# First attention: exponentials kept in PSUM and scaled on the way to SBUF; keys rotated before the residual

## The chip, the cores and the metric

One Trainium2 chip, all 8 cores, each of which runs the same program on its own half of one batch element. A core has TensorE (matrix products, out of SBUF into PSUM), VectorE, ScalarE, GpSimd (which reads and writes SBUF only) and DMA queues; engines run on their own and meet at semaphores. The metric is the device time of one execution on the slowest core, in microseconds (us), lower is better.

## The reference, cut to what matters

```python
def _L0_xattn_ref(teacher_logits, teacher_features, Wq, bq, Wk, bk):
    query = jnp.einsum('bnc,dc->bnd', teacher_features, Wq) + bq
    key = jnp.einsum('bnc,dc->bnd', teacher_features, Wk) + bk
    energy = jnp.einsum('bnd,bmd->bnm', query, key)
    attention = jax.nn.softmax(energy, axis=-1)
    return jnp.einsum('bln,bmn->blm', teacher_logits, attention)
...
x = x + _L0_xattn_ref(_layernorm(x), ctx_1024, ...)
x = x + _L0_ffn_ref(_layernorm(x), ...)     # h = gelu(x @ w1 + b1); (h @ w2 + b2) * sigmoid(router)
x = x + _L1_xattn_ref(_layernorm(x), ctx_1024, pos, pos, Wq, Wkv, Wout, bout)   # 32 heads of 16, rotary keys and queries
x = x + _L1_ffn_ref(_layernorm(x), weight, bias)                               # ternary weights
```

x is (4, 512, 512), the context (4, 512, 256). All of it is float32. Products are made of rounded halves: each operand is split into a high part (float32r) and the rest, and TensorE adds three products (high by high, high by rest, rest by high). So nearly every operand is copied (high part) and subtracted (rest) by ScalarE, VectorE or GpSimd first.

## The kernel before

A core has 256 tokens of x (two tiles of 128, `x[:, i, :]`) and the 512 rows of the context of its batch element (four tiles). The instructions of each engine stand in its queue in the order in which they are written, and it waits at semaphores. PSUM has 8 banks of 128x512; `psum_plan` gives every use of a bank its number, `group` waits till it is filled, `wait_read` and `wait_bank` till it has been read. All lines are those of the profile.

The stages that the change touches:

- **First attention.** TensorE makes the energies E of four context tiles in banks 2 to 5. VectorE takes the row maxima (line 895). ScalarE writes exp(E - max) from PSUM into the SBUF tensor `att`, with the row sums in `rsum` (line 687), and the bank is free. VectorE makes the reciprocals of the sums (line 905), and scales `att` in place in SBUF (line 910, `att_done`). Between them VectorE writes the layer norm's `xn` of the two token tiles (line 878), from SBUF to SBUF. ScalarE then copies the second attention's raw keys (banks 6, 7, 0, 1) into `kr` (line 691).
- **Transposes and product.** TensorE transposes `xn` (line 432) into banks 6 and 7, then `att` (line 441, 16 transposes, each waits for its tile of `att`) into banks 2 to 5, and multiplies (line 382). ScalarE and VectorE make the halves `xth`, `xtl`, `atth`, `attl`.
- **GpSimd meanwhile** splits the second attention's value weights, `wkvh` and `wkvl` (lines 1077, 1079), and the first chunk of the layer weights, `w1h` and `w1l` (lines 1168, 1170), from SBUF to SBUF.
- **Behind the product.** VectorE adds it to x (line 926) and makes the second layer norm; GpSimd makes its inverse roots (line 1065), adds `xn` to `x` (line 1176, the residual of the hidden layer, `x_res`), rotates the four key tiles `kr` (lines 1091 twice, 1096, 1099 for each) and stages them by four heads, `kstg` (`key_stage(q)`: lines 1106, 1107, 1109). TensorE needs each key stage for `key_stack(q)` (line 500, transposes), and these stand in its queue between parts of the hidden layer: hidden 0 to 3, second(0), hidden 4 and 5, key_stack(0), second(1, 0), key_stack(1), second(1, 1), key_stack(2), hidden 6, key_stack(3), hidden 7 and so on.
- **VectorE in the hidden layer** makes, in this order: the rest `w1l` of chunk 1 (line 919), the router, b2 times the router added to x (line 951, waits for `x_res`), `split_hidden(0)` (lines 958, 960, twice each), `w2l` 0 (line 923), `w1l` 2, `split_hidden(1)`, `w2l` 1 and 2, `w1l` 3, `split_hidden(2)`, a memset of `qst` (line 972), `w1l` of the query weights, `w2l` 3.

## Time and profile before

| | us |
|---|---|
| three runs, median (lowest to highest) | 208.72 (207.77 to 210.35) |
| profiled execution, span of its slowest core (6) | 215.5 |
| same execution, slowest core of the other die (2) | 206.6 |
| page of core 6: PE, DVE, ACT, POOL busy | 189.0, 150.3, 116.8, 116.6 |
| TensorE's waits for `att` (line 910), core 2 | 7.4 |
| TensorE's wait for `w2l` (line 923), core 2 | 6.1 |
| TensorE's waits for `kstg` (line 1109), core 2 | 4.8 |

PE is TensorE's products, PEld its weight loads, DVE is VectorE, ACT ScalarE, POOL GpSimd. The spans are those of one profiled execution, in which the cores of one die had a lower clock of TensorE; so its slowest core is above the median of the runs, and the rows below are those of core 2, of the die whose clock was not lowered. The granted clock is given as a share of the full 2.4 GHz.

### The profile page before, as it was taken

The numbers are of one execution on the slowest core, as the hardware profiler recorded it, in microseconds if no ns is written. First come the engines' busy times: TensorE is split into PE (matmuls) and PEld (weight loads), VectorE is DVE, ScalarE is ACT, GpSimd is POOL, SyncE is SP. The second block draws the span as 40 slices with busy tenths as digits, with TensorE's granted clock in tenths as the row PEclk, the third lists the DMA queues.
The fourth block names the chain that finished last, engine by engine and source line by source line (L and its number), as shares of the span: only waits on it lengthen the run. The fifth ranks groups of instructions, "written<-read, shape, count | busy, mean of one in ns | idle before, by whom it ended". The sixth has DMA issues, their size and how long they took to land.

```text
span 215.5 us, 3861 instructions; the slowest of 8 cores (204.6 to 215.5 us)
## 1 busy us (share of the span) xinstructions
PE 189.0 (88%) x1386; PEld 156.5 (73%) x1386; DVE 150.3 (70%) x241; ACT 116.8 (54%) x232; POOL 116.6 (54%) x183
## 2 busy tenths in 40 slices
PE   8689339999937999399999979999999999999784
PEld 5468138879936898299887766887878888768573
DVE  2789994679999998942242798678777787743362
ACT  3257316145875029223723787878777787767400
POOL 3335950189999999993042877566654740003020
PEclk9789856888875888757888888888888888888999
DMA  5999100097441050310005300000000000000002
GB/s 135 297 307 344 53 0 3 9 298 278 158 155 79 2 195 0 134 64 0 0 0 198 97 0 1 4 1 4 2 5 2 4 1 4 1 4 5 0 0 97
DMA packets 4210, 15.85 MB, mean 74 GB/s; under 512 B 480, under 2 KB 1248, under 8 KB 2784
## 3 DMA queue, kind: packets, MB, share of 16 engines
q1 hardware_dynamic: 4192, 15.62, 21.9%
q8 instruction: 11, 0.18, 0.3%
q14 instruction: 7, 0.06, 0.1%
HBM read 15.02 MB, written 0.52 MB: 72 GB/s over the span
## 4 chain that ended last, share of the span: by engine, by line
PE 55%; POOL 22%; DVE 12%; ACT 5%; DMA 2%; issue 2%; SPq 0%; POOLq 0%; ACTq 0%; DVEq 0%
PE banks L382 20%; PE banks L618 9%; PE banks L607 9%; PE banks L585 9%; POOL kstg L1109 5%; POOL rbuf L1091 5%; POOL kr L1099 4%; DVE att L910 4%; POOL kr L1096 3%; DMA wqk<-in_wqk 2%; POOL kstg L1107 2%; POOL kstg L1106 2%; PE banks L441 2%; PE banks L500 2%; PE banks L591 1%
## 5 line engine op out<-in xcount | busy, mean ns | idle before, releaser
L1008 DVE TENSOR_REDUCE nmx<-banks 128x1 f32<-128x512 f32 x64 | 42.4, 688 | 15.1 <-PE banks L585 14.7
L804 ACT ACTIVATE wt<-banks 128x512 f32<-128x512 f32 x64 | 36.6, 597 | 5.1 <-PE banks L607 4.1
L607 PE MATMUL banks<-qst,kst 128*128 128x256 f32 x128 | 30.6, 332 | 0.5 <-ACT wt L804 0.4
L585 PE MATMUL banks<-kst,qst 128*128 128x512 f32 x64 | 30.6, 489 | 0.0
L607 PEld LDWEIGHTS banks<-qst,kst 128*128 128x128 f32 x128 | 23.7, 218 | 5.3 <-ACT wt L804 2.7
L1065 POOL TENSOR_TENSOR rstd<-veps,small_sb 128x1 f32<-128x1 f32 x8 | 4.4, 553 | 33.5 <-DVE veps L870 33.5
L382 PE MATMUL banks<-x2h,w1h 128*128 128x256 f32 x64 | 20.5, 320 | 0.0
L618 PE MATMUL banks<-wt,va 128*17 128x128 f32 x512 | 19.7, 303 | 0.5 <-ACT wt L804 0.5
L382 PE MATMUL banks<-x2l,w1h 128*128 128x256 f32 x64 | 20.1, 315 | 0.0
L382 PE MATMUL banks<-x2h,w1l 128*128 128x256 f32 x64 | 20.1, 315 | 0.0
L382 PE MATMUL banks<-w2h,gh 128*128 128x512 f32 x32 | 15.0, 468 | 4.7 <-ACT w2h L699 4.7
L733 ACT ACTIVATE g<-banks,small_sb 128x256 f32<-128x256 f32 x16 | 6.7, 472 | 22.3 <-PE banks L382 22.2
L1151 POOL TENSOR_SCALAR nms<-nmx 128x4 fp32r<-128x4 f32 x16 | 3.2, 198 | 28.6 <-DVE nmx L1008 28.6
L585 PEld LDWEIGHTS banks<-kst,qst 128*128 128x128 f32 x64 | 13.5, 213 | 4.4 <-issue 3.1
L618 PEld LDWEIGHTS banks<-wt,va 128*17 128x17 f32 x512 | 14.4, 105 | 3.1 <-issue 1.2
L382 PEld LDWEIGHTS banks<-x2h,w1h 128*128 128x128 f32 x64 | 14.8, 231 | 0.4 <-issue 0.3
L382 PEld LDWEIGHTS banks<-x2l,w1h 128*128 128x128 f32 x64 | 14.8, 232 | 0.0
L382 PEld LDWEIGHTS banks<-x2h,w1l 128*128 128x128 f32 x64 | 14.8, 231 | 0.0
L1109 POOL TENSOR_TENSOR kstg<-kr,kstg 128x256 fp32r<-128x256 f32 x8 | 14.3, 1789 | 0.7
L382 PE MATMUL banks<-w2l,gh 128*128 128x512 f32 x32 | 14.5, 452 | 0.0
L382 PE MATMUL banks<-w2h,gl 128*128 128x512 f32 x32 | 14.4, 452 | 0.0
L1106 POOL TENSOR_SCALAR kstg<-kr 128x256 fp32r<-128x256 f32 x8 | 7.8, 976 | 11.8 <-PE banks L500 11.7
(181 smaller groups left out, 477.0 us busy)
## 6 DMA issues: line engine op xcount, KB each, us to landing
w1r<-in_w SPq DMA_DIRECT2D x4, 1024.0 KB, 12.5
w2r<-in_w SPq DMA_DIRECT2D x4, 1024.0 KB, 8.3
wkv<-in_wkv SPq DMA_DIRECT2D x2, 512.0 KB, 7.4
w1r<-in_l_wq SPq DMA_DIRECT2D x1, 1024.0 KB, 5.2
w2r<-in_l_wout SPq DMA_DIRECT2D x1, 1024.0 KB, 4.9
w2r<-in_l_wt SPq DMA_DIRECT2D x1, 1024.0 KB, 4.9
ct<-in_ctx SPq DMA_DIRECT2D x2, 256.0 KB, 4.2
x<-in_x SPq DMA_DIRECT2D x1, 512.0 KB, 6.9
```

The source lines that it names most:

```text
L382: mm = pe.matmul(dst, a_, b_, start=(first and n == 0), stop=(last and n == len(terms) - 1))
L585: pe.matmul(wait_bank(pe, "M", (u, n)), qst[:, u % RING, n // 2, n % 2, :], kst[:, 2 * q + n // 2, :], start=True, stop=True).then_inc(fil ...
L607: mm = pe.matmul(bank[number % SCORE_BANKS][:, pr * 2 * P:(pr + 1) * 2 * P], kst[:, 2 * q + pr, cols(n)], qst[:, u % RING, pr].rearrange(" ...
L618: mm = pe.matmul(bank[4][32 * h:32 * h + HD + 1, cols(u % 4)], va[:, k, 4 * q + h, :], wt[:, (CT * u + k) % WT_RING, cols(h)], start=(k == ...
L733: last = act.activation(g[:, c % 2, f % FPC, :], src[:, j * N:(j + 1) * N], ACT.Gelu_apprx_tanh, bias=b1[:, f:f + 1])
L804: act.activation(wt[:, number % WT_RING, :], bank[number % SCORE_BANKS], ACT.Exp, scale=float(HD) ** -0.5).then_inc(exp_done, 1)
L910: dve.tensor_scalar(att[:, i, :], att[:, i, :], rrec[:, i:i + 1], None, ALU.mult).then_inc(att_done, 1)
L1008: dve.tensor_reduce(nmx[:, u, n:n + 1], group(dve, "M", (u, n)), AX.X, ALU.max, negate=True).then_inc(emptied("M", (u, n)), 1)
L1091: last = pool.tensor_tensor(r2[:, :, :, e], z2[:, :, :, 1 - e], sind[:, i, :, e].unsqueeze(1).to_broadcast([P, H, 2 * HALF]), ALU.mult)
L1099: pool.tensor_tensor(kr[:, i, :], kr[:, i, :], rbuf[:, 0, :], ALU.add).then_inc(k_rope, 1)
L1106: pool.tensor_scalar(sv[:, :, :, 1, :], src, 1.0, 0.0, ALU.mult, ALU.add)
L1109: pool.tensor_tensor(sv[:, :, :, 2, :], src, f32(sv[:, :, :, 0, :]), ALU.subtract).then_inc(kst_done, 1)
```

## The change

The exponentials are written back to their PSUM bank (`e_exp` counts them). VectorE scales tiles 0 to 2 and ScalarE tile 3 from PSUM into `att`, which frees the bank; TensorE waits for the banks' readers where it waited for `att_done`. In VectorE's queue the two writes of `xn` stand between and behind the scalings. GpSimd rotates the four key tiles before it adds the residual, and VectorE's b2 additions move from before `split_hidden(0)` to before `split_hidden(2)`.

```diff
--- before.py
+++ after.py
@@ -52,6 +52,7 @@
 LEAD = 3
 WARM_UP = 10
 KEEP_UP = 6
+ATT_DVE = 3
 
 
 SM_IDENT, SM_B1 = 0, P
@@ -269,8 +270,8 @@
         const_set, ident_round, warm_set, zeros_set = (sem(n) for n in ("const_set", "ident_round", "warm_set", "zeros_set"))
         wqk_hi, wqk_lo, ctx_hi, ctx_lo, wkv_hi, wkv_lo = (sem(n) for n in ("wqk_hi", "wqk_lo", "ctx_hi", "ctx_lo", "wkv_hi", "wkv_lo"))
         ln_stats, ln_aggr, ln_eps, ln_rstd, ln_xn = (sem("ln_" + n) for n in ("stats", "aggr", "eps", "rstd", "xn"))
-        qk_hi, e_max, e_rec, att_done, xt_hi, at_hi, x2_hi, av_zero = (sem(n) for n in (
-            "qk_hi", "e_max", "e_rec", "att_done", "xt_hi", "at_hi", "x2_hi", "av_zero"))
+        qk_hi, e_max, e_exp, e_rec, xt_hi, at_hi, x2_hi, av_zero = (sem(n) for n in (
+            "qk_hi", "e_max", "e_exp", "e_rec", "xt_hi", "at_hi", "x2_hi", "av_zero"))
         z_done, z_exp, z_den, router_done, x_res, x_b2 = (sem(n) for n in ("z_done", "z_exp", "z_den", "router_done", "x_res", "x_b2"))
         w1_first_hi, w1_first_lo, w1_his, w1_los, w2_his, w2_los, wout_lo = (sem(n) for n in ("w1_first_hi", "w1_first_lo", "w1_his", "w1_los", "w2_his", "w2_los", "wout_lo"))
         gelu_done, g_hi, g_lo, f2_chunk = (sem(n) for n in ("gelu_done", "g_hi", "g_lo", "f2_chunk"))
@@ -437,7 +438,7 @@
             for k in range(CT):
                 dst = wait_bank(pe, "AT", k)
                 for i in range(CT):
-                    pe.wait_ge(att_done, i + 1)
+                    wait_read(pe, "E", i)
                     tr = pe.transpose(dst[:, cols(i)], att[:, i, cols(k)], ident)
                 tr.then_inc(filled("AT", k), 1)
 
@@ -684,8 +685,12 @@
             act.activation(warm[:, 2:3], minus_half, ACT.Exp)
             for i in range(CT):
                 act.wait_ge(e_max, i + 1)
-                act.activation(att[:, i, :], group(act, "E", i), ACT.Exp, bias=nmax[:, i:i + 1],
-                               accum_out=rsum[:, i:i + 1]).then_inc(emptied("E", i), 1)
+                e = group(act, "E", i)
+                act.activation(e, e, ACT.Exp, bias=nmax[:, i:i + 1], accum_out=rsum[:, i:i + 1]).then_inc(e_exp, 1)
+            for i in range(ATT_DVE, CT):
+                act.wait_ge(e_rec, i + 1)
+                act.wait_ge(e_exp, i + 1)
+                act.activation(att[:, i, :], bank[PLAN["E", i][0]], ACT.Identity, scale=rrec[:, i:i + 1]).then_inc(emptied("E", i), 1)
 
             def key_copy(i):
                 act.activation(kr[:, i, :], group(act, "KP", i), ACT.Copy).then_inc(emptied("KP", i), 1)
@@ -899,15 +904,23 @@
                     ln_stats_of(0, 1)
                 elif i == 2:
                     ln_variance(0, 1)
+            def row_scale(i):
+                dve.wait_ge(e_exp, i + 1)
+                dve.reciprocal(rrec[:, i:i + 1], rsum[:, i:i + 1]).then_inc(e_rec, 1)
+
+            def normalise(i):
+                dve.wait_ge(e_rec, i + 1)
+                dve.tensor_scalar(att[:, i, :], bank[PLAN["E", i][0]], rrec[:, i:i + 1], None, ALU.mult).then_inc(emptied("E", i), 1)
+
+            row_scale(0)
+            row_scale(1)
+            normalise(0)
+            normalise(1)
             ln_apply(0, 0)
-            for i in range(CT):
-                wait_read(dve, "E", i)
-                dve.reciprocal(rrec[:, i:i + 1], rsum[:, i:i + 1]).then_inc(e_rec, 1)
-                if i == 0:
-                    ln_apply(0, 1)
-            for i in range(CT):
-                dve.wait_ge(e_rec, i + 1)
-                dve.tensor_scalar(att[:, i, :], att[:, i, :], rrec[:, i:i + 1], None, ALU.mult).then_inc(att_done, 1)
+            row_scale(2)
+            row_scale(3)
+            normalise(2)
+            ln_apply(0, 1)
             for i in range(T):
                 rest_tokens("XT", i, xtl, xth, xt_hi)
             for k in range(CT):
@@ -944,11 +957,6 @@
             dve.tensor_scalar(den[:], ez[:], 1.0, None, ALU.add).then_inc(z_den, 1)
             dve.wait_ge(z_den, 1)
             dve.reciprocal(router[:], den[:]).then_inc(router_done, 1)
-            dve.wait_ge(router_done, 1)
-            dve.wait_ge(ld["b2"], 16)
-            for i in range(T):
-                dve.wait_ge(x_res, i + 1)
-                dve.scalar_tensor_tensor(x[:, i, :], b2[:], router[:, i:i + 1], x[:, i, :], ALU.mult, ALU.add).then_inc(x_b2, 1)
 
             def split_hidden(c):
                 for p in (2 * c, 2 * c + 1):
@@ -966,6 +974,11 @@
             w2_rest(1)
             w2_rest(2)
             w1_rest(3)
+            dve.wait_ge(router_done, 1)
+            dve.wait_ge(ld["b2"], 16)
+            for i in range(T):
+                dve.wait_ge(x_res, i + 1)
+                dve.scalar_tensor_tensor(x[:, i, :], b2[:], router[:, i:i + 1], x[:, i, :], ALU.mult, ALU.add).then_inc(x_b2, 1)
             split_hidden(2)
 
             group(dve, "F1", 5)
@@ -1171,12 +1184,12 @@
             for i in range(T):
                 inverse_root(1, i)
 
+            pool.wait_ge(tables, 2)
+            for i in range(CT):
+                rotate_keys(i)
             for i in range(T):
                 pool.wait_ge(ln_xn, T + i + 1)
                 pool.tensor_tensor(x[:, i, :], x[:, i, :], xn[:, i, :], ALU.add).then_inc(x_res, 1)
-            pool.wait_ge(tables, 2)
-            for i in range(CT):
-                rotate_keys(i)
             pool.wait_ge(k_rope, CT)
             for q in range(QUADS - 1):
                 key_stage(q)
```

The queue of VectorE behind the last row maximum of the first attention, before (L905 the reciprocals, L910 the scalings, L878 the normalised tokens, L884 the rest of their transposes):

```order
L878 TENSOR_SCALAR xn<-x,mv,rstd 128x512 [waits ln_rstd]
L905 RECIPROCAL rrec<-rsum 128x1 [waits bank_free2]
L878 TENSOR_SCALAR xn<-x,mv,rstd 128x512 [waits ln_rstd]
L905 RECIPROCAL rrec<-rsum 128x1 [waits bank_free3]
L905 RECIPROCAL rrec<-rsum 128x1 [waits bank_free4]
L905 RECIPROCAL rrec<-rsum 128x1 [waits bank_free5]
L910 TENSOR_SCALAR att<-att,rrec 128x512 [waits e_rec] x4
L884 TENSOR_TENSOR xtl<-banks,xth 128x4x128 [waits xt_hi] x2
L915 TENSOR_TENSOR attl<-banks,atth 128x512 [waits at_hi] x4
```

and after the change (L909, L913, L883, L889):

```order
L909 RECIPROCAL rrec<-rsum 128x1 [waits e_exp] x2
L913 TENSOR_SCALAR att<-banks,rrec 128x512 [waits e_rec] x2
L883 TENSOR_SCALAR xn<-x,mv,rstd 128x512 [waits ln_rstd]
L909 RECIPROCAL rrec<-rsum 128x1 [waits e_exp] x2
L913 TENSOR_SCALAR att<-banks,rrec 128x512 [waits e_rec]
L883 TENSOR_SCALAR xn<-x,mv,rstd 128x512 [waits ln_rstd]
L889 TENSOR_TENSOR xtl<-banks,xth 128x4x128 [waits xt_hi] x2
```

Two scalings now stand ahead of the first `xn`, the third ahead of the second `xn`, and they read banks, not `att`.

ScalarE at the same place, from its last exponential on (L691 and L696 are the copies of the raw keys), before:

```order
L687 ACTIVATE att,rsum<-banks,nmax 128x512 [waits bank_ready5,e_max]
L691 ACTIVATE kr<-banks 128x512 [waits bank_ready6]
L691 ACTIVATE kr<-banks 128x512 [waits bank_ready7]
L691 ACTIVATE kr<-banks 128x512 [waits bank_ready0]
L691 ACTIVATE kr<-banks 128x512 [waits bank_ready1]
L707 ACTIVATE xth<-banks 128x4x128 [waits bank_ready6]
```

and after:

```order
L689 ACTIVATE banks,rsum<-banks,nmax 128x512 [waits bank_ready5,e_max]
L693 ACTIVATE att<-banks,rrec 128x512 [waits e_exp,e_rec]
L696 ACTIVATE kr<-banks 128x512 [waits bank_ready6]
L696 ACTIVATE kr<-banks 128x512 [waits bank_ready7]
L696 ACTIVATE kr<-banks 128x512 [waits bank_ready0]
L696 ACTIVATE kr<-banks 128x512 [waits bank_ready1]
L712 ACTIVATE xth<-banks 128x4x128 [waits bank_ready6]
```

One scaling, which waits for a reciprocal of VectorE, stands ahead of the key copies.

GpSimd from the inverse roots of the second layer norm to the first key stage, before (L1176 the residual; the rotation of the second and third tile is left out):

```order
L1065 TENSOR_TENSOR rstd<-veps,small_sb 128x1 [waits ln_eps] x2
L1176 TENSOR_TENSOR x<-x,xn 128x512 [waits ln_xn] x2
L1091 TENSOR_TENSOR rbuf<-kr,sind 128x256 [waits bank_free6,tables]
L1091 TENSOR_TENSOR rbuf<-kr,sind 128x256
L1096 TENSOR_TENSOR kr<-kr,cosd 128x512 [waits k_sin]
L1099 TENSOR_TENSOR kr<-kr,rbuf 128x512 [waits k_cos]
...
L1091 TENSOR_TENSOR rbuf<-kr,sind 128x256 [waits k_rope,bank_free1]
L1091 TENSOR_TENSOR rbuf<-kr,sind 128x256
L1096 TENSOR_TENSOR kr<-kr,cosd 128x512 [waits k_sin]
L1099 TENSOR_TENSOR kr<-kr,rbuf 128x512 [waits k_cos]
L1106 TENSOR_SCALAR kstg<-kr 128x16x16 [waits k_rope]
```

and after (L1192 the residual):

```order
L1078 TENSOR_TENSOR rstd<-veps,small_sb 128x1 [waits ln_eps] x2
L1104 TENSOR_TENSOR rbuf<-kr,sind 128x256 [waits bank_free6,tables]
L1104 TENSOR_TENSOR rbuf<-kr,sind 128x256
L1109 TENSOR_TENSOR kr<-kr,cosd 128x512 [waits k_sin]
L1112 TENSOR_TENSOR kr<-kr,rbuf 128x512 [waits k_cos]
...
L1104 TENSOR_TENSOR rbuf<-kr,sind 128x256 [waits k_rope,bank_free1]
L1104 TENSOR_TENSOR rbuf<-kr,sind 128x256
L1109 TENSOR_TENSOR kr<-kr,cosd 128x512 [waits k_sin]
L1112 TENSOR_TENSOR kr<-kr,rbuf 128x512 [waits k_cos]
L1192 TENSOR_TENSOR x<-x,xn 128x512 [waits ln_xn] x2
L1119 TENSOR_SCALAR kstg<-kr 128x16x16 [waits k_rope]
```

The two residual additions moved from ahead of the 16 instructions of the rotation to behind them; the first key stage stands behind both in either kernel.

## Rows read from the trace of the kernel before

**Rows 1.** Cores of the profiled execution: span, mean granted TensorE clock.
```profile
core 2: 206.6 us, clock 0.934
...
core 6: 215.5 us, clock 0.807
```

**Rows 2.** Chain that ended last, core 2: start us, us, what.
```profile
21.89 8.99 DVE att L910 x3
...
30.93 3.43 PE banks L441 x14
```

**Rows 3.** VectorE's timeline, core 2: start us, us, engine, line, operation, out<-in, count.
```profile
19.97 0.54 DVE L878 TENSOR_SCALAR xn<-x,mv,rstd 128x512 f32<-128x512 f32 x1
...
21.82 9.46 DVE L910 TENSOR_SCALAR att<-att,rrec 128x512 f32<-128x512 f32 x4
```

**Rows 4.** GpSimd's timeline over the same stretch, core 2.
```profile
20.07 1.36 POOL L1077 TENSOR_SCALAR wkvh<-wkv 128x1024 fp32r<-128x1024 f32 x1
21.51 2.41 POOL L1079 TENSOR_TENSOR wkvl<-wkv,wkvh 128x1024 fp32r<-128x1024 f32 x1
23.89 2.07 POOL L1168 TENSOR_SCALAR w1h<-w1r 128x2048 fp32r<-128x2048 f32 x1
26.05 4.54 POOL L1170 TENSOR_TENSOR w1l<-w1r,w1h 128x2048 fp32r<-128x2048 f32 x1
```

**Rows 5.** Line 910, core 2: ns min/median/max, first and last start.
```profile
L910 DVE TENSOR_SCALAR att<-att,rrec x4: 474/2256/4708, 21.8 to 30.8; 128x512 f32<-128x512 f32 x4
```

**Rows 6.** ScalarE's timeline behind the last exponential, core 2.
```profile
20.77 2.05 ACT L691 ACTIVATE kr<-banks 128x512 f32<-128x512 f32 x4
```

**Rows 7.** Timeline of both engines around the residual, core 2.
```profile
44.44 0.55 POOL L1065 TENSOR_TENSOR rstd<-veps,small_sb 128x1 f32<-128x1 f32 x1 [1.67 <-DVE veps L870]
...
44.96 1.28 POOL L1176 TENSOR_TENSOR x<-x,xn 128x512 f32<-128x512 f32 x1
45.03 1.49 DVE L878 TENSOR_SCALAR xn<-x,mv,rstd 128x512 f32<-128x512 f32 x1 [0.67 <-POOL rstd L1065]
...
46.60 1.29 POOL L1176 TENSOR_TENSOR x<-x,xn 128x512 f32<-128x512 f32 x1 [0.36 <-DVE xn L878]
...
47.84 2.13 POOL L1091 TENSOR_TENSOR rbuf<-kr,sind 128x256 f32<-128x256 f32 x2
47.90 0.69 DVE L884 TENSOR_TENSOR x2l<-banks,x2h 128x512 fp32r<-128x512 f32 x1 [0.78 <-ACT x2h L707]
```

**Rows 8.** Timeline of both engines in the rotation of the keys, core 2.
```profile
62.70 1.59 POOL L1096 TENSOR_TENSOR kr<-kr,cosd 128x512 f32<-128x512 f32 x1
63.09 3.35 DVE L923 TENSOR_TENSOR w2l<-w2r,w2h 128x2048 fp32r<-128x2048 f32 x1
64.38 3.20 POOL L1099 TENSOR_TENSOR kr<-kr,rbuf 128x512 f32<-128x512 f32 x1
```

**Rows 9.** Timeline of the engines at the third key stage, core 2.
```profile
82.11 1.92 ACT L695 ACTIVATE w1h<-w1r 128x2048 fp32r<-128x2048 f32 x1
...
84.89 0.77 DVE L960 TENSOR_TENSOR gl<-g,gh 128x512 fp32r<-128x512 f32 x1
...
86.01 6.64 POOL L1109 TENSOR_TENSOR kstg<-kr,kstg 128x256 fp32r<-128x256 f32 x1
...
86.46 3.47 DVE L972 MEMSET qst<- 128x4096 f32 x1 [0.80 <-issue]
89.86 2.22 DVE L919 TENSOR_TENSOR w1l<-w1r,w1h 128x2048 fp32r<-128x2048 f32 x1
```

**Rows 10.** Busy us (instructions) by stretch, granted clock; core 2 twice, core 7 twice.
```profile
33.70:37.10 3.40, 3.40 (x11) 2.77 (x10) 1.70 (x3) 2.85 (x3) 0.00 (x0) 0.50 0.00 0
...
91.70:98.50 6.80, 5.79 (x30) 5.79 (x31) 3.10 (x2) 1.10 (x2) 5.95 (x7) 0.50 0.13 51
...
30.00:33.40 3.40, 3.33 (x15) 3.12 (x16) 3.07 (x7) 1.80 (x3) 0.00 (x0) 0.50 0.02 5
33.40:36.80 3.40, 3.40 (x16) 2.78 (x16) 1.30 (x2) 2.40 (x2) 0.00 (x0) 1.00 0.00 0
```

## Prediction

> **What bounds the kernel now.** I read the cores first [rows 1]. The page shows core 6, whose die ran at a mean granted clock of 0.81, so I work on core 2, the slowest core of the other die: 206.6 us. The median of the three runs is 208.72 us, 2.1 us above that span; I sum against 206.6 and add 2.1. All times below are core 2's.
>
> Second, the chain of waits of core 2 [rows 2]. It leaves TensorE in two places. From 21.89 to 30.88 it lies on VectorE's scaling of `att`, and TensorE then does the transposes. From the residual at 44.96 [rows 7] on it lies on GpSimd, which rotates and stages keys, up to one 6.64 us instruction (third key stage, line 1109 [rows 9]), for which TensorE's transposes (line 500) wait.
>
> Third, the timelines of VectorE and GpSimd over the first place [rows 3, 4]. Four scalings that could take 0.47 us take 9.46 together, up to 4.71 for one [rows 3, 5]. They start with the GpSimd instructions and end just after them: wkvl ends 23.92, w1h 25.96, w1l 30.59, and the scalings end near 24.2, 26.3, 30.9. So two operations on SBUF shut each other out for whole instructions, and who starts first goes first. The third scaling sits behind w1l's 4.54 us. An operation of VectorE that reads PSUM does not wait: `x2l` takes 0.69 us with GpSimd's `rbuf` products beside it, while `xn` from SBUF takes 1.49 behind the 1.28 us residual [rows 7].
>
> **The change, part by part.** *Scaling from PSUM.* The row maxima end and VectorE is free at 19.97, as now. Two reciprocals bring it to about 20.15. The scaling from PSUM is not in the trace; from below it is the 0.47 of the SBUF form [rows 5], from above the 0.69 of `x2l`, which reads PSUM and SBUF [rows 7]. I take 0.6. Two of them, and `xn` of tile 0 asks at 21.35. GpSimd's wkvh now starts at 20.07 with nobody ahead: it lost 0.3 us behind `xn` (which ended 20.51), so 1.06 remains and it ends 21.13. wkvl starts 21.21, ahead of 21.35 (with 0.47 the two would meet; that is a 1.8 us gain more, the range's business). So `xn` 0 waits till wkvl's end, 21.21 + 2.41 = 23.6, and ends 23.9. Two reciprocals and the third scaling end 24.6. `xn` 1 asks then and finds w1h, which got the ports at 23.9 and keeps them 1.9 us: `xn` 1 ends 26.1. w1l comes after it and nobody waits for it any more. That is the point of the edit: 30.9 becomes 26.1.
>
> What now ends last? TensorE must transpose xn 0 and xn 1 first, in order. The bank for xn 0 is the one ScalarE's first key copy empties, and ScalarE first does the fourth scaling, which waits for the fourth reciprocal (24.05): 24.1 to 24.7, first copy done 25.2 (four take 2.05 [rows 6]). xn 0's transposes are done by 26.1, so this hides behind `xn` 1; with that cover gone it would cost up to 0.9. Then 4 + 16 transposes at the 0.21 us each that 14 take now (about 3.4 less the overlap of the last [rows 2]): 26.15 + 4.3 = 30.4. The products of x and attention begin at 34.0 now. **First term: 3.6 us.**
>
> *The clock there.* From 33.7 to 37.1 TensorE is at 0.50, that is 1.2 GHz: 11 matmuls pass, seven of them products that take 0.2 us longer each, 1.4 us [rows 10]. On core 7 the same transposes filled 30.0 to 33.4 (busy 3.33 of 3.40) and the clock from 33.4 on was 1.00, 2.4 GHz [rows 10]. After the change 20 transposes stand without a gap from 26.15 to 30.4, as on core 7, so I take the clock to be back when the products start. **Second term: 1.4 us** (bounds 0 and 1.7).
>
> *Keys before the residual; b2 later.* Both edits change order, not work. In the stretch from GpSimd's `rstd` at 44.44 to its third key stage it issues 26 instructions, residual included, before and after. VectorE issues the same 22 operations that need the second pair of ports up to the memset of `qst`. They alternate strictly: `w2l` 0 waits for `kr`, the next `kr` for `w2l` 0, and so on [rows 8]. So VectorE's b2 pair (2 x 0.55 of work) moves from before the first hidden split to before the third, and TensorE gets `w2l` 0 3.5 us earlier and key stage 0 1.5 us later, but the time at which both engines have done their work is the same. What goes is GpSimd's 0.36 us wait for xn 1 between the residuals (46.24 to 46.60 [rows 7]), and `xn` 1 waits for a 0.86 us `rbuf` product (half of 2.13, less a wait) instead of 1.28. VectorE's next claim moves with it, so I count 0.1. **Third term: 0.1 us.**
>
> The end of that stretch is what TensorE waits for. Now the 1109 of key stage 2 starts at 86.01. VectorE has ended its split at 85.66 and begins the memset, after which `w1l` follows at 89.86 and ends 92.08 [rows 9]; only then does 1109 finish, 0.6 later. Its own work is 0.6 to 0.7, so it loses 5.9. Counting the alternation through, VectorE's last split comes after the 25th GpSimd instruction in both kernels, the 26th is 1107, and 1109 asks about 0.5 us after the memset began. It loses the same 5.9 us, and key stage 2 is ready at 92.6 on the old scale, less the first two terms.
>
> *The clock behind it.* TensorE now idles before key stage 2 and then runs at 0.50 from 91.7 to 98.5 [rows 10], in which 24 + 8 matmuls and transposes lose about 2.8 us. After the change its work is spread otherwise: it waits for key stage 0 (until about 82.0 on the old scale), runs its second slow stretch there, where time is not short, and has only about 1.5 us of idle left before key stage 2. The loss of 2.8 then falls away wholly, or half where the clock drops for a shorter stretch. I take 2.0. **Fourth term: 2.0 us** (bounds 0 and 2.8).
>
> The stages behind (attention) keep order and work; nothing there waits for the residual. Sum: 3.6 + 1.4 + 0.1 + 2.0 = 7.1. 206.6 - 7.1 = 199.5, plus 2.1: **201.6 us**.
>
> **Rivals.**
> A, the forecast: 200 to 203.5. Chance 0.50.
>
> B, GpSimd gets one step ahead, so that its 1109 passes before the memset. For: the alternation hangs on small leads: VectorE's first router product asks about 0.2 us before GpSimd's next one, and 1109 misses now by half a microsecond. TensorE would then go from its second layer straight into key stage 2, at about 91.0 instead of 92.6 (1.6), with no drop of the clock (0.8): 201.6 - 2.4 = 199.2, to 198 if key stage 0 comes early too. Another way to it is that the memset itself doesn't hold the ports, and what 1109 lost to was the `w1l` behind it: its high half now is ready at 82.11 + 1.92 = 84.03 [rows 9], well before; after the change ScalarE does it 1.5 us later, at about the split's end, and 1109 could slip in. The Trainium skill ("SBUF — State Buffer", section "Who interferes with whom") says that a VectorE instruction with at most one SBUF input outside the two-port modes does not contend with GpSimd; by it a memset would not block, and this case's trace shows 1109 still held through it [rows 9]. Chance 0.12.
>
> C, the clock does not come back early in the first place, nor later: 3.6 + 0.1 and at most 0.7 of the rest: 204.3 to 205.0. For: on core 2 transposes from 30.9 on didn't bring it before 37.1. Against: core 7. Chance 0.20.
>
> D, GpSimd one step behind: 1107 of key stage 2 is the one caught, and 1109 then queues behind `w2l` 3 as well: 2.14 + 0.3 later, 201.6 + 2.4 = 204.0. Chance 0.09.
>
> E, slower: a PSUM source doesn't spare the ports, because the result still goes to SBUF. Then the scalings and `xn` alternate with wkvh, wkvl, w1h and w1l as now, but xn 1 is last of all: scaling 0 after 21.1, 1 after 23.6, `xn` 0 after 25.8, scaling 2 after w1l, 30.5, `xn` 1 at 30.9. The 20 transposes end at 35.2 instead of 34.0: 1.2 us slower, and no clock gain: 209.9. It decides from the point at which scaling 1 doesn't end before 21.2. Against it: `x2l` writes SBUF from PSUM and does not wait [rows 7]. Chance 0.06.
>
> Left, 0.03, something that none of these is, such as a later stage that answers to the shift.
>
> **How the numbers follow.** 2% (4.2 us, about what a measurement of this kernel can tell) is at 204.5. Faster: A 0.50, B 0.12, half of C 0.10, most of D 0.07: 0.79. Within 2%: the rest of C and D, E: 0.18. Slower by over 2%: 0.03. Range: B's end 198.0 to 205.5, just above C; E and the rest stay out.
>
> **What would show it.** Scalings (after: VectorE, `att` from `banks`) of 0.6 to 0.7 us, three of them; `xn` 1 ending near 26; TensorE's attention transposes as one piece that ends 3.6 us earlier; the granted clock at 1.00 in the products; `xn` 0 long (2.5 us) behind wkvl; ScalarE's scaling at 24.1. Then key stage 2's 1109 again at about 6.6 us beside the memset (A), about 1 (B), or 1107 that long (D); a wait of TensorE for key stage 0 of some 5 us that is not there now, and the clock behind key stage 2. Wrong would be: an `att` row of over 1 us (E), or products at 0.4 us each (C).

## The result, and the profile after

The changed kernel takes 201.42 us (median of 4 runs, 201.25 to 202.85); the kernel before took 209.53 us beside it (median of 4, 207.77 to 211.41). The ratio is 0.969, with a 95% interval of 0.964 to 0.974. Some executions of either kernel show a lower granted clock on one die or both and most of these take 6 to 12 us longer, which is why the ratio compares only runs of the same kind.

The spans and granted clocks of the cores of the kernel after:

```profile
core 0: 198.3 us, clock 0.948
...
core 2: 195.3 us, clock 0.964
...
core 7: 199.4 us, clock 0.941
```

I read core 7, the slowest, against core 2 of before (206.6 us, [rows 1]). The runs' median lies 2.0 us above its span; before it was 2.1. To compare stages I count from the end of VectorE's last row maximum (19.56 on core 7 after, 20.06 on core 2 before), by which point both kernels have done the same work. Times are read from the two timelines and are starts of the instructions named.

| from the last row maximum's end to | before | after | gained in this stretch | forecast |
|---|---|---|---|---|
| first product of x and attention | 13.95 | 10.30 | 3.65 | 3.6 |
| sum of x (VectorE) | 20.26 | 16.04 | 0.57 | 1.4 |
| transposes of key stage 2 | 72.65 | 68.35 | 0.08 | 0.1 |
| last sum of the second layer | 98.50 | 91.81 | 2.39 | 2.0 |
| end | 186.53 | 179.79 | 0.05 | 0 |

That is 6.74 us in all; the other 0.5 of the 7.2 us between the two spans is the start, where the row maxima ended that much sooner on this core.

The first place, VectorE's timeline of core 7 after (start us, us, engine, line, operation, out<-in, count):

```profile
19.67 1.41 DVE L913 TENSOR_SCALAR att<-banks,rrec 128x512 f32<-128x512 f32 x2
21.00 2.37 DVE L883 TENSOR_SCALAR xn<-x,mv,rstd 128x512 f32<-128x512 f32 x1
...
23.48 0.75 DVE L913 TENSOR_SCALAR att<-banks,rrec 128x512 f32<-128x512 f32 x1
24.14 1.26 DVE L883 TENSOR_SCALAR xn<-x,mv,rstd 128x512 f32<-128x512 f32 x1
```

GpSimd's timeline beside it:

```profile
19.58 1.06 POOL L1090 TENSOR_SCALAR wkvh<-wkv 128x1024 fp32r<-128x1024 f32 x1
20.72 2.36 POOL L1092 TENSOR_TENSOR wkvl<-wkv,wkvh 128x1024 fp32r<-128x1024 f32 x1
23.04 2.09 POOL L1181 TENSOR_SCALAR w1h<-w1r 128x2048 fp32r<-128x2048 f32 x1
25.21 4.60 POOL L1183 TENSOR_TENSOR w1l<-w1r,w1h 128x2048 fp32r<-128x2048 f32 x1
```

Where [rows 3] had one group of 9.46 us, the three scalings run 0.75 each, and the first two pass while GpSimd works on wkvh. Both `xn`, which read and write SBUF, wait: the first ends 0.3 us behind wkvl (23.08), the second 0.3 us behind w1h (25.13). w1l's 4.60 us now stand behind everything that TensorE needs. ScalarE's part, from its timeline:

```profile
23.53 0.69 ACT L693 ACTIVATE att<-banks,rrec 128x512 f32<-128x512 f32 x1 [3.15 <-DVE rrec L909]
24.12 2.05 ACT L696 ACTIVATE kr<-banks 128x512 f32<-128x512 f32 x4
```

The chain of waits of core 7 (start us, us, what), where [rows 2] had 8.99 us of `att`:

```profile
19.70 1.39 DVE att L913 x2
21.08 2.29 DVE xn L883
23.53 0.69 ACT att L693
24.22 0.50 ACT kr L696
24.85 1.94 PE banks L433 x8
26.79 3.41 PE banks L442 x16
30.21 5.38 PE banks L383 x20
...
81.21 6.66 POOL kstg L1122
```

The chain still comes to GpSimd's third key stage, and its last addition, now line 1122, still takes 6.65 us where it has 0.7 of work. The timeline there answers to [rows 9]:

```profile
79.16 1.90 ACT L700 ACTIVATE w1h<-w1r 128x2048 fp32r<-128x2048 f32 x1
...
80.09 0.77 DVE L968 TENSOR_TENSOR gl<-g,gh 128x512 fp32r<-128x512 f32 x1
...
81.21 6.65 POOL L1122 TENSOR_TENSOR kstg<-kr,kstg 128x256 fp32r<-128x256 f32 x1
81.66 3.47 DVE L985 MEMSET qst<- 128x4096 f32 x1 [0.80 <-issue]
...
85.06 2.22 DVE L932 TENSOR_TENSOR w1l<-w1r,w1h 128x2048 fp32r<-128x2048 f32 x1
```

TensorE's transposes of key stages 0 and 2, with its idle time ahead of them in brackets. Core 2 before:

```profile
80.59 0.84 PE L500 MATMUL banks<-ident_r,kstg 128*128 128x128 f32 x8 [0.38 <-issue]
...
92.71 1.25 PE L500 MATMUL banks<-ident_r,kstg 128*128 128x128 f32 x8 [4.40 <-POOL kstg L1109]
```

and core 7 after:

```profile
77.40 1.23 PE L501 MATMUL banks<-ident_r,kstg 128*128 128x128 f32 x8 [4.69 <-issue]
...
87.91 0.87 PE L501 MATMUL banks<-ident_r,kstg 128*128 128x128 f32 x8 [1.56 <-POOL kstg L1122]
```

The long wait has moved from key stage 2 to key stage 0.

Busy time by stretch on core 7 (after the length: PE, PEld, DVE, ACT, POOL busy with instructions, granted clock, DMA share, GB/s), which answers to [rows 10]:

```profile
30.40:35.30 4.90, 4.90 (x20) 4.08 (x19) 1.00 (x2) 2.24 (x2) 0.00 (x0) 0.81 0.00 0
...
74.80:81.60 6.80, 4.20 (x16) 3.56 (x17) 5.99 (x7) 2.90 (x3) 6.55 (x8) 0.50 0.01 2
...
88.40:95.40 7.00, 7.00 (x63) 6.96 (x62) 2.92 (x3) 2.90 (x6) 6.54 (x9) 1.00 0.43 150
```

The products of attention ran at 0.81, neither the 0.50 of before nor the 1.00 of the forecast. The other three cores of its die (4 to 6) show 0.81 there too, while core 0 shows 1.00 over the same stretch, so this row is not what the change itself does; the next section has the same kernel without it. The low clock of the second layer lies at 74.8 to 81.6, ahead of the wait for key stage 2, and the stretch behind key stage 2, which took 6.8 us at 0.50 before, ran at 1.00 with 63 matmuls in 7 us.

### The profile page after: what moved, and what is told of

The parts are those of the page before. It is cut to its first block, busy times and chain, and to the rows that moved or that the text cites. A ratio compares the mean times of both kernels' runs of the same rounds, so it can differ in the third digit from the quotient of the medians.

```text
span 199.4 us, 3862 instructions; the slowest of 8 cores (195.3 to 199.4 us)
## 1 busy us (share of the span) xinstructions
PE 176.3 (88%) x1386; PEld 144.3 (72%) x1386; DVE 144.8 (73%) x240; ACT 116.1 (58%) x233; POOL 116.9 (59%) x183
## 4 chain that ended last, share of the span: by engine, by line
PE 57%; POOL 24%; DVE 6%; ACT 6%; issue 3%; DMA 2%; SPq 0%; ACTq 0%; POOLq 0%; DVEq 0%
PE banks L383 20%; PE banks L586 8%; PE banks L608 8%; PE banks L619 8%; POOL rbuf L1104 6%; POOL kstg L1122 4%; POOL kr L1112 4%; POOL kr L1109 3%; POOL x L1192 3%; DMA wqk<-in_wqk 2%; PE banks L433 2%; POOL kstg L1120 2%; POOL kstg L1119 2%; PE banks L442 2%; PE banks L501 1%
## 5 line engine op out<-in xcount | busy, mean ns | idle before, releaser
L608 PE MATMUL banks<-qst,kst 128*128 128x256 f32 x128 | 27.9, 306 | 0.5 <-ACT wt L809 0.5
L586 PE MATMUL banks<-kst,qst 128*128 128x512 f32 x64 | 28.0, 449 | 0.3 <-DVE nmx L1021 0.2
L608 PEld LDWEIGHTS banks<-qst,kst 128*128 128x128 f32 x128 | 20.3, 189 | 5.5 <-ACT wt L809 2.8
L383 PE MATMUL banks<-x2h,w1h 128*128 128x256 f32 x64 | 18.3, 286 | 0.1
L383 PE MATMUL banks<-x2l,w1h 128*128 128x256 f32 x64 | 18.1, 283 | 0.0
L383 PE MATMUL banks<-x2h,w1l 128*128 128x256 f32 x64 | 18.1, 283 | 0.0
L619 PE MATMUL banks<-wt,va 128*17 128x128 f32 x512 | 17.1, 274 | 0.4 <-ACT wt L809 0.4
L749 ACT ACTIVATE kst<-banks 128x512 fp32r<-128x512 f32 x16 | 8.7, 598 | 10.6 <-PE banks L501 10.6
L936 DVE TENSOR_TENSOR w2l<-w2r,w2h 128x2048 fp32r<-128x2048 f32 x4 | 12.8, 3227 | 0.0
L383 PEld LDWEIGHTS banks<-x2h,w1h 128*128 128x128 f32 x64 | 12.2, 191 | 0.5 <-issue 0.5
```

What stands on the lines that cost most here:

```text
L383: mm = pe.matmul(dst, a_, b_, start=(first and n == 0), stop=(last and n == len(terms) - 1))
L586: pe.matmul(wait_bank(pe, "M", (u, n)), qst[:, u % RING, n // 2, n % 2, :], kst[:, 2 * q + n // 2, :], start=True, stop=True).then_inc(fil ...
L608: mm = pe.matmul(bank[number % SCORE_BANKS][:, pr * 2 * P:(pr + 1) * 2 * P], kst[:, 2 * q + pr, cols(n)], qst[:, u % RING, pr].rearrange(" ...
L619: mm = pe.matmul(bank[4][32 * h:32 * h + HD + 1, cols(u % 4)], va[:, k, 4 * q + h, :], wt[:, (CT * u + k) % WT_RING, cols(h)], start=(k == ...
L749: act.activation(kst[:, n, :], group(act, "KT", n), ACT.Copy).then_inc(emptied("KT", n), 1)
L936: dve.tensor_tensor(w2l[c % SLOTS][:], w2r[c % SLOTS][:], f32(w2h[c % SLOTS][:]), ALU.subtract).then_inc(w2_los, 1)
```

## The experiments

**The kernel after once more**, beside the first three experiments on another chip.

> The changed kernel again, as the measure for the others on this chip: ratio 0.969 to the kernel before, about 201.5 us.

Measured: ratio 0.9675 (0.9625 to 0.9724). The result repeats. In its profile no core shows 0.81 anywhere. Core 1, which as core 7 above has its first product 10.28 us behind the last row maximum (at 29.65), over the next stretch:

```profile
30.50:35.30 4.80, 4.80 (x22) 3.96 (x22) 1.11 (x3) 1.93 (x2) 0.00 (x0) 1.00 0.00 0
```

Its sum of x comes 5.23 us behind the first product, against 6.31 on core 2 of before and 5.74 on core 7 above. Its other stretches are those of core 7 above: 52.3 us to the transposes of key stage 2, 23.4 to the last sum, 88.0 to the end.

**The attention part alone**: the order of keys, residual and b2 stays as before.

```diff
@@ VectorE, ahead of split_hidden(0) instead of ahead of split_hidden(2)
+            for i in range(T):
+                dve.wait_ge(x_res, i + 1)
+                dve.scalar_tensor_tensor(x[:, i, :], b2[:], router[:, i:i + 1], x[:, i, :], ALU.mult, ALU.add).then_inc(x_b2, 1)
@@ GpSimd: the residual ahead of rotate_keys again
```

> The attention part alone: exponentials in PSUM and scaled from there; the residual stands before the key rotation and b2 before the first hidden split, as before the change. Theory (gain by terms, the last term due to the order of keys, residual and b2): it gains the first two terms, about 5 us (ratio 0.976 to the kernel before), the products start 9.4 to 10.3 us after the last row maximum, and TensorE runs at 1.2 GHz behind key stage 2 as before. Rival (the better clock there comes from the earlier start of everything, not from the order): it gains the full 6.7 to 7.5 us (ratio 0.965 to 0.968) and the clock is at 2.4 GHz behind key stage 2.

Measured: 203.36 us, ratio 0.977 (0.972 to 0.982), 4.6 us less than the 208.0 of before. The first product stands 9.5 us behind the last row maximum (median of the cores), as in the kernel after (9.6). Two stretches of core 0 behind key stage 2 (columns as above):

```profile
88.50:92.00 3.50, 3.50 (x20) 3.50 (x20) 1.09 (x1) 0.66 (x2) 3.33 (x6) 0.58 0.00 0
92.00:95.50 3.50, 3.50 (x34) 3.50 (x33) 1.20 (x2) 1.81 (x4) 2.51 (x4) 1.00 0.00 0
```

So without the new order the clock is low here, in part of the stretch: from the transposes of key stage 2 to the layer's last sum core 0 takes 24.9 us, where core 2 of before took 25.85 and core 7 of after 23.46; over all cores it is 24.7 to 25.3. Ahead of these transposes TensorE idles 4.39 us, as before (4.40), and not the 1.56 of the kernel after. On cores 0 and 2 the clock falls once more in the attention stages and takes 1.5 us back.

**The order alone**: attention as before; keys, residual and b2 as after. It ran twice.

```diff
@@ VectorE: the b2 loop ahead of split_hidden(2); GpSimd:
+            pool.wait_ge(tables, 2)
+            for i in range(CT):
+                rotate_keys(i)
             for i in range(T):
                 pool.wait_ge(ln_xn, T + i + 1)
                 pool.tensor_tensor(x[:, i, :], x[:, i, :], xn[:, i, :], ALU.add).then_inc(x_res, 1)
-            pool.wait_ge(tables, 2)
-            for i in range(CT):
-                rotate_keys(i)
```

> The order part alone: keys before the residual and b2 later, exponentials and scalings as before the change. Theory: key stage 2 is ready 0.1 us earlier at most, but TensorE's idle time before it is shorter and its slow stretch lies elsewhere: 2 to 2.4 us faster (ratio 0.989), first product 13.9 us after the last row maximum as now. Rival: no gain without the attention part, ratio 1.00, slow clock behind key stage 2 as now.

> The kernel before with only the order changed (keys before the residual, b2 later), once more for a comparison of times. From the milestones of the first such run (key stack 2 to the last sum of the second layer in 23.46 us instead of 25.8, all else unchanged): 2.1 to 2.3 us faster than before, 206.0 to 206.4 us, ratio 0.989 to 0.990. By the theory of the prediction (2.0 + 0.1) the same. Rival: what is gained there is given back behind it, 208, ratio 0.998 to 1.

Measured, the first time: no ratio, but six of the eight cores show no 0.81. Core 0, behind key stage 2:

```profile
91.00:94.40 3.40, 3.07 (x28) 3.08 (x29) 2.42 (x1) 1.09 (x2) 3.32 (x4) 1.00 0.84 265
...
```

The clock is at 1.00; from the transposes to the last sum core 0 takes 23.46 us, as after, and so do the other five within 0.1. Here TensorE waits 5.97 us for key stage 0 and only 0.74 for key stage 2. So the order moves the low clock away by itself. Up to key stage 2 it gives what the forecast had: from the sum of x on it is 52.3 us on these six cores, 52.4 on every core of before. But on the slower two of them (0 and 2) the clock falls once more at 121, in the attention stages, and from the last sum to the end they take 89.5 us instead of 88.0. So 1.5 of the 2.4 us are given back there, and the one run whose clock was nowhere lowered took 207.44 us, beside 207.45 to 208.20 of before. The rival of the second expectation is right in part.

Measured, the second time: ratio 0.992 (0.989 to 0.994), 1.8 us, with both kernels at a granted clock of about 0.81. This is not the price of the order at the full clock: on seven of its eight profiled cores the third key stage's addition got ahead of the memset (83.75 to 84.80 on core 0, memset at 85.00) and took 1.05 us, as in the first way named under rival B. That 0.977 times 0.992 is 0.969 is therefore no proof that the parts add up. By stretches they overlap: up to the last sum of the second layer the medians of the cores without 0.81 lie 6.6 us (attention alone), 2.8 us (order alone) and 7.9 us (both) below before.

**The scalings from SBUF**: everything as after, but the exponentials go to `att` in SBUF and are scaled there.

```diff
-                act.activation(e, e, ACT.Exp, bias=nmax[:, i:i + 1], accum_out=rsum[:, i:i + 1]).then_inc(e_exp, 1)
+                act.activation(att[:, i, :], e, ACT.Exp, bias=nmax[:, i:i + 1], accum_out=rsum[:, i:i + 1]).then_inc(e_exp, 1)
...
-                dve.tensor_scalar(att[:, i, :], bank[PLAN["E", i][0]], rrec[:, i:i + 1], None, ALU.mult).then_inc(emptied("E", i), 1)
+                dve.tensor_scalar(att[:, i, :], att[:, i, :], rrec[:, i:i + 1], None, ALU.mult).then_inc(emptied("E", i), 1)
```

> The changed kernel with its order of instructions and its split between VectorE and ScalarE, but the exponentials go to SBUF and are scaled in place there, as before the change. Theory (what matters is that a scaling out of PSUM doesn't wait for GpSimd): the scalings alternate with GpSimd's four splits again, the second xn ends about 11 us after the last row maximum (5.8 in the changed kernel), the first product comes after 15.3 us (9.4 to 10.3), and the time is about 5 us above the changed kernel, 206 to 207 us (ratio 0.99). Rival (the order of scalings and xn, or ScalarE's share, made the gain): within 1 us of the changed kernel, ratio 0.97.

Measured: no ratio; the one run that can stand beside the others took 206.38 us (expected 206 to 207). VectorE's timeline of core 0:

```profile
19.45 3.74 DVE L913 TENSOR_SCALAR att<-att,rrec 128x512 f32<-128x512 f32 x2
23.11 2.11 DVE L883 TENSOR_SCALAR xn<-x,mv,rstd 128x512 f32<-128x512 f32 x1
...
25.32 4.55 DVE L913 TENSOR_SCALAR att<-att,rrec 128x512 f32<-128x512 f32 x1
29.79 0.54 DVE L883 TENSOR_SCALAR xn<-x,mv,rstd 128x512 f32<-128x512 f32 x1
```

The third scaling waits for w1l again (4.55 us) and the second `xn` ends 10.98 us behind the last row maximum instead of 5.84; the first product comes at 15.2, against 13.95 before and 10.3 after. So the whole of the first term hangs on where the scaling reads, and with an SBUF source the new order of VectorE's queue costs 1.3 us up to there: rival E's sum of 1.2, in the world in which its mechanism holds. (The diff leaves out ScalarE's one scaling, which reads `att` here too.)

**All four scalings on VectorE**, none on ScalarE.

```diff
-ATT_DVE = 3
+ATT_DVE = 4
...
             normalise(2)
+            normalise(3)
             ln_apply(0, 1)
```

> The changed kernel with the fourth scaling on VectorE too (0.67 us more there, between the third and the second xn), so that ScalarE's key copies follow its exponentials at once. In the changed kernel the last things before TensorE's token transposes are that scaling and the first key copy on ScalarE, not xn 1 as forecast. Theory: xn 1 still ends behind GpSimd's w1h (5.8 us after the last row maximum), token tile 0 is transposed before it, and the first product comes 0.5 to 0.9 us earlier: 0.5 to 1 us faster than the changed kernel (ratio to the kernel before 0.965). Rival (xn 1 sets the start): no difference, ratio 0.969.

Measured: ratio 0.9678 (0.9628 to 0.9727), as the kernel after. The second `xn` ends 5.84 us behind the last row maximum as before the edit, since it waits for w1h either way, and the first product comes at 9.5 (median of the cores) against 9.6. So the 0.5 to 0.9 us that I expected did not come, and the rival did: the chain's two ScalarE rows above are there by a hair, and taking them away uncovers `xn`.

**The memset elsewhere.** In the first kernel it stands behind both splits of weights; in the second between them.

```diff
             split_hidden(2)
-            group(dve, "F1", 5)
-            dve.memset(f32(qst[:].rearrange("p r a h n -> p (r a h n)")), 0.0).then_inc(qst_zero, 1)
             w1_rest(CHUNK_Q)
             w2_rest(3)
+            group(dve, "F1", 5)
+            dve.memset(f32(qst[:].rearrange("p r a h n -> p (r a h n)")), 0.0).then_inc(qst_zero, 1)
             split_hidden(3)
```

> The changed kernel with VectorE's memset of qst moved behind w1l of the query weights and w2l 3. Theory (the third key stage's last instruction is held by the memset and the rest behind it, together 5.9 us): it is held by w1l alone, takes about 2.7 us instead of 6.65, key stage 2 is ready about 4 us earlier; TensorE then does not wait for it but for its own second layer, and gains 1.6 us or a little more: ratio 0.959 to 0.962. Rival (only w1l holds it and the memset is beside the point): 2.2 us less or the same, with TensorE's gain nil.

> The changed kernel with the memset between w1l of the query weights and w2l 3. Theory A (the memset holds GpSimd's ports itself): the third key stage's last instruction runs between w1l and the memset or is held by both (2.7 or 7 us), and the next key stage's first instruction is held by the memset and w2l 3, some 5 us or more. Theory B (a memset holds nothing; what passed ahead of GpSimd was the rest behind it, which reads two tensors and asked early): the same picture beside w2l 3, but GpSimd instructions that fall in the memset's first microseconds run at their own 0.4 to 0.75 us. Time: as with the memset last, 0.959 to 0.965.

Measured: 0.963 (0.960 to 0.966) for the first; two runs of 199.65 and 200.17 us for the second. The third key stage is ready 3.9 us sooner, but TensorE starts on it only 1.6 us sooner: it is itself the limit then. Of these 1.6, four of the eight cores of the first kernel give 1.5 back, where the clock falls once more behind the second layer (at 115.3 on core 3, its slowest), and the ratio of 0.963 is just short of the 0.959 to 0.962 expected. What these two were worth most for is who waits for whom. GpSimd's timeline of core 1 with the memset between the splits:

```profile
81.61 0.40 POOL L1120 TENSOR_SCALAR kstg<-kr 128x256 fp32r<-128x256 f32 x1
82.09 0.74 POOL L1122 TENSOR_TENSOR kstg<-kr,kstg 128x256 fp32r<-128x256 f32 x1
84.45 2.90 POOL L1119 TENSOR_SCALAR kstg<-kr 128x256 fp32r<-128x256 f32 x1 [1.62 <-PE banks L501]
```

and VectorE and ScalarE beside it:

```profile
81.47 3.47 DVE L986 MEMSET qst<- 128x4096 f32 x1 [0.80 <-issue]
84.86 2.23 DVE L936 TENSOR_TENSOR w2l<-w2r,w2h 128x2048 fp32r<-128x2048 f32 x1
...
81.58 1.92 ACT L704 ACTIVATE w2h<-w2r 128x2048 fp32r<-128x2048 f32 x1
```

The two-input addition at 82.09 runs its 0.74 us right under the memset, unhindered. The instruction of 84.45, still under the memset, is held until w2l has ended. Between the two, at 83.50, `w2h` was finished, for which w2l waits. With the memset last it is the same on core 1: of GpSimd's instructions beside it one of 0.74 us (from just ahead of its recorded start) and one of 0.41 pass, and the next is held from 88.73 to 90.97, after the split queued behind the memset had been released by its GELU at 88.6. So it seems not to be the memset that shuts GpSimd out but the instruction from SBUF that stands behind it with all its inputs ready.

**That reading put to the test**: the kernel after, with one wait that keeps the split away until the memset has ended.

```diff
             dve.memset(f32(qst[:].rearrange("p r a h n -> p (r a h n)")), 0.0).then_inc(qst_zero, 1)
+            dve.wait_ge(qst_zero, 1)
             w1_rest(CHUNK_Q)
```

> The kernel after, with one wait added: VectorE's w1l split behind the memset of qst waits until the memset has ended, so that it is not at the engine's door while the memset runs. Theory N (what shuts GpSimd out during the memset is not the memset but the two-input subtraction queued behind it, whose inputs are ready since 81 us): key stage 2's addition (line 1122), 6.65 us now, takes about 0.75 beside the memset, key stage 2 is ready 5.9 us sooner, and TensorE, which is then free only 1.6 us before the old time, starts its transposes 1.3 to 1.6 us sooner: 199.9 to 200.3 us. Theory M (the memset itself shuts GpSimd out, as the prediction had it): the addition ends with the memset at the earliest, 3.9 us or more, TensorE gains what the w1l split took, 1.0 to 1.6 as well, but the row reads 4 us or more. The row decides, not the time.

Measured: 210.85 us, ratio 0.970 (0.966 to 0.974), at a granted clock of about 0.82, so that its time can't be set beside the others'. Core 0:

```profile
78.10 0.77 DVE L968 TENSOR_TENSOR gl<-g,gh 128x512 fp32r<-128x512 f32 x1
79.21 0.73 POOL L1123 TENSOR_TENSOR kstg<-kr,kstg 128x256 fp32r<-128x256 f32 x1
79.67 3.47 DVE L985 MEMSET qst<- 128x4096 f32 x1 [0.80 <-ACT w1h L700]
83.17 2.53 DVE L932 TENSOR_TENSOR w1l<-w1r,w1h 128x2048 fp32r<-128x2048 f32 x1
```

The addition starts 0.34 us behind the split of the hidden and 0.46 ahead of the memset's row, as in the kernel after (80.86, 81.21, 81.66), and takes 0.73 us instead of 6.65. Cores 5 and 6 show the same. On the other five it had got ahead of the memset (1.05 us), as it did with the order alone at that clock, so they decide nothing. What decides is the same edit made on the next kernel, at the full clock, with all eight cores alike; its rows stand at the end of this section.

**Tokens first**: all four scalings on VectorE (`ATT_DVE = 4`) and behind both `xn`, and GpSimd's split of the value weights, the second half of wkv, waits until the two `xn` are done.

```diff
-            row_scale(0)
-            row_scale(1)
-            normalise(0)
-            normalise(1)
             ln_apply(0, 0)
-            row_scale(2)
-            row_scale(3)
-            normalise(2)
             ln_apply(0, 1)
+            for i in range(CT):
+                row_scale(i)
+            for i in range(CT):
+                normalise(i)
@@ GpSimd, ahead of the second half of wkv
+                    pool.wait_ge(ln_xn, T)
```

> The changed kernel with both xn first, then four reciprocals and four scalings from PSUM on VectorE, and GpSimd's value weights (wkvh, wkvl) held back till both xn stand. It is a try for a faster version and a test of the first term: if what TensorE waits for in this stage is only the two xn behind GpSimd's long splits (2.1 us behind wkvl, 1 us behind w1h), then both xn end 1 us after the last row maximum, the scalings 4 us after it, and the first product comes after 5.5 to 6.5 us (9.4 to 10.3 in the changed kernel): 3 to 4.5 us faster than the changed kernel, ratio 0.948 to 0.955. Rival (GpSimd's splits are needed soon, so holding them back costs as much): ratio 0.969 or more.

Measured: ratio 0.946 (0.941 to 0.950), runs of 196.0 to 197.3 us. VectorE and GpSimd on core 1:

```profile
19.35 0.99 DVE L883 TENSOR_SCALAR xn<-x,mv,rstd 128x512 f32<-128x512 f32 x2
20.26 0.34 DVE L909 RECIPROCAL rrec<-rsum 128x1 f32<-128x1 f32 x4
20.52 2.71 DVE L913 TENSOR_SCALAR att<-banks,rrec 128x512 f32<-128x512 f32 x4
...
20.51 1.06 POOL L1089 TENSOR_SCALAR wkvh<-wkv 128x1024 fp32r<-128x1024 f32 x1 [1.04 <-DVE xn L883]
```

and the granted clock of the next 5 us:

```profile
24.00:29.00 5.00, 5.00 (x28) 4.27 (x27) 2.81 (x5) 3.52 (x5) 4.92 (x3) 1.00 0.02 7
```

The last two operations from SBUF now run at their own 0.5 us each, and the four scalings behind them read PSUM and do not wait. The first product comes 5.24 us behind the last row maximum on every core, with the clock at 1.00 in between on core 1. GpSimd loses 1.04 us, and nobody waits for that.

**Both**: tokens first and the memset last; and tokens first with the wait behind the memset.

> Two edits on the kernel after together: all four scalings on VectorE ahead of both token normalisations, with GpSimd's low half of wkv waiting for the normalised tokens, and the memset of qst behind the last splits of weights. The first alone gave 196.9 us (0.946), the second alone 200.3 (1.1 us less than after). If the two add up: first product 5.2 us behind the last row maximum, transposes of key stage 2 at 60.3 to 60.9 instead of 62.4, 195.2 to 195.8 us, ratio 0.938 to 0.941. Rival: TensorE is the limit from the second layer on in the first of them already, or its clock drops elsewhere for the freed time: 196.5 to 197, ratio 0.945.

> The same four scalings first, and the memset where it is, with the w1l split made to wait for its end. Theory N: line 1122 of key stage 2 at about 0.75 us and the same time as with the memset moved behind the splits, within 0.4 us: 195.2 to 195.9, ratio 0.938 to 0.941. Theory M: 1122 at 4 us or more, and half of the gain or none: 196.2 to 196.9.

Measured: one run each at the full clock, 195.53 and 195.44 us; before ran only at the lower clock beside them, so there is no ratio. By milestones (median of the cores) the transposes of key stage 2 start 61.5 and 61.1 us behind the last row maximum against 62.4 with tokens first alone, and the end comes at 172.8 and 172.7 against 173.9: 1.1 us. These are the fastest versions, some 6 us below the kernel after.

The second differs from tokens first by the one wait. The third key stage's addition on core 1 with tokens first:

```profile
75.14 6.65 POOL L1121 TENSOR_TENSOR kstg<-kr,kstg 128x256 fp32r<-128x256 f32 x1
```

and with the wait added:

```profile
73.76 0.73 POOL L1122 TENSOR_TENSOR kstg<-kr,kstg 128x256 fp32r<-128x256 f32 x1
...
74.21 3.47 DVE L982 MEMSET qst<- 128x4096 f32 x1 [0.80 <-ACT w1h L700]
77.72 2.29 DVE L929 TENSOR_TENSOR w1l<-w1r,w1h 128x2048 fp32r<-128x2048 f32 x1
```

It is 6.65 us on all eight cores without the wait and 0.73 or 0.74 on all eight with it, and in both it starts 0.35 us behind the split of the hidden. Theory N holds, M is out. The stage is ready 5.9 us sooner, exactly what the row had lost; but 4.7 us of that are slack in front of TensorE.

## Why the prediction was right, and where it was not

**Term 1, the scalings (3.6 us): 3.65 on core 7.** GpSimd's order, both `xn` waits and w1l behind them came as worked out; a scaling took 0.75 us, above my upper bound of 0.69, but two follow each other at 0.67 (the chain has 1.39 for two). `xn` 1 ended 5.84 us behind the last row maximum (forecast 26.1 less 20.06, 6.0), and the products began 10.30 behind it (forecast 10.3). The cover of ScalarE's scaling held: the run without it gained 0.1 us at most. The 3.6 is the slow cores' value, though. On core 2, whose clock did not fall to 0.50, the products came 8.14 behind the row maximum, a gain of 5.8; the forecast took the transposes at their slow 0.21 us each everywhere.

**Term 2, the clock in the products (1.4): too large; 0.57 on core 7, 1.08 with no core at 0.81.** The step that failed is that the clock is back when the products start. On core 7 it was at 0.50 until 30.4, 0.5 us behind the first product, and what came then was 0.81. In the kernel after once more it was at 0.50 until 30.5, 0.85 us behind the first product, and then at 1.00; the products took 5.23 us there instead of 6.31. So the gain is there and 0.3 smaller than forecast, and the other 0.5 of core 7 is the 0.81 of its die, not the change. Rival C, in which the clock stays low through the products as it did until 37.1 before, did not come.

**Term 3, the order by itself (0.1): 0.08.** GpSimd and VectorE alternate as counted, and the third key stage loses its 5.9 us to the instruction. The runs with the order alone have the same 0.1 in that stretch, and the attention part alone has none of it.

**Term 4, the clock behind key stage 2 (2.0): 2.39.** The row 88.40:95.40 at 1.00 is the one that the prediction asked for, and TensorE's rows show the reason that it gave: 4.69 us of waiting for key stage 0 with the low clock there, and 1.56 left before key stage 2. The pair of single-part runs shows that the order alone brings the clock back wholly, the attention part alone 0.9 of the 2.4 us. That a later stage can answer stood only in its remainder of 0.03: with either part alone two cores lose 1.5 us to one more fall of the clock, which no core of the kernel after shows.

The sum of 7.1 for the span met 7.2 partly because errors cancel: 0.8 us too much in term 2 (0.3 without the 0.81), 0.4 too little in term 4 and 0.5 of an earlier start that the forecast did not have. That part of the agreement is luck. The result lies in rival A's 200 to 203.5.

**One reading was wrong, though it cost nothing.** The prediction took the memset for the holder of the ports, and turned a rule down for it: the Trainium skill ("SBUF — State Buffer", section "Who interferes with whom") has a VectorE instruction with at most one SBUF input outside the two-port modes not contend with GpSimd. The rule agrees with the runs: an addition of GpSimd took 0.74 us under a memset. GpSimd's addition was held by the split queued behind the memset, and from the start, which made the two look like one. The second way named under rival B was thus the true mechanism, and the case came near to it: in the kernel after, `w1h` is finished at 81.06 and the addition starts at 81.21; on core 2 of before the two were 1.98 us apart (84.03 and 86.01). Whether 0.15 us more would have let it slip in, no run tried. What B would have brought is shown by the memset moved last and by the wait: about 1.1 us of its 2.4, since TensorE is then its own limit, and from the transposes of key stage 2 to the last sum it gains only 0.1 us more.

**Rival E** (a PSUM source doesn't spare the ports) is out by the `att` rows of 0.75 us, and its arithmetic is borne out by the run with an SBUF source. **D** did not occur on any core.

## What to carry to other kernels

Two engines that shut each other out here alternated by whole instructions. Write both queues side by side, and look for the long instruction behind which something stands that another engine needs. Reading its operand from PSUM took the scaling out of that queue, and letting the two that must read SBUF go first, with the other engine made to wait for them, was worth another 4.5 us (201.4 to 196.9). When an instruction is held under a long neighbour, look at what stands queued behind the neighbour before blaming it: one wait tells them apart. And compare stretches on cores with the same clock: the level of one die can look like a missed term.

## What the runs showed of the hardware

A VectorE subtraction of two SBUF tensors shuts GpSimd out once its inputs are ready, although it still stands behind a running instruction: an addition of GpSimd took 6.65 us where the memset and w1l followed, 0.73 us with a wait between the two (all eight cores either way). The memset of 4096 fp32 elements per partition itself held nothing in these runs.

A scaling of 128x512 fp32 from PSUM takes 0.75 us on VectorE (0.47 from SBUF, [rows 5]), one every 0.67; ScalarE's takes 0.69.

TensorE's granted clock is not the same over the cores of one execution: in the stage before the products it fell to 0.50 on core 7 and not on core 2 of the kernel after, which is 2.2 us at the first product (10.30 and 8.14). On core 7 it then stood at 0.81 and not at 1.00 for 4.9 us, which is 0.5 us in the products. In some kernels single cores also show one more fall to 0.50 in the attention stages, and take 89.5 us instead of 88.0 from the second layer's last sum to the end; so part of what the earlier stages gained is given back on the slowest core. What makes it fall there was not studied, and stays open.
